# The SSM's second layer with weights stationary and slots moving, its result turned back on TensorE

### What is the reference?

```python
norm = _layernorm(x) * (1.0 + scale[:, None]) + shift[:, None]
norm = jnp.where(m, norm, 0.0)
fwd = _ssm_fallback(norm, ssm_w1, ssm_b1, ssm_w2, ssm_b2)     # gelu(u @ w1 + b1) @ w2 + b2
bwd = jnp.flip(_ssm_fallback(jnp.flip(norm, axis=1), bwd_w1, bwd_b1, bwd_w2, bwd_b2), axis=1)
ssm_out = jnp.where(m, fwd + bwd, 0.0)
x = x + gate_msa[:, None] * ssm_out
ff_ada = jax.nn.silu(t) @ ffada_w + ffada_b
shift_mlp, scale_mlp, gate_mlp = jnp.split(ff_ada, 3, axis=1)
ff_norm = _layernorm(x) * (1.0 + scale_mlp[:, None]) + shift_mlp[:, None]
h = jax.nn.gelu(ff_norm @ ff_w1 + ff_b1, approximate=True)    # 512 -> 1024
ff_out = h @ ff_w2 + ff_b2                                    # 1024 -> 512
return x + gate_mlp[:, None] * ff_out
```

### Which lines change?

In the SSM's layer 2 a 128x128 block of weights becomes the stationary operand and the 288 slots of the hidden values the moving one: for each step `m` four blocks of output features, three products each, into four banks of PSUM. The result has features on partitions. ScalarE copies two banks and VectorE two into `xhat`; TensorE turns them back into `ps_o[0..2]` by 12 transposes behind the first step of tile 2's layer 1; and VectorE adds the bias behind its work on that step.

```diff
--- before.py
+++ after.py
@@ -145,6 +145,7 @@
         again, again_raw, again_hi, again_lo, again_in, again_stored = (
             sem("again"), sem("again_raw"), sem("again_hi"), sem("again_lo"), sem("again_in"), sem("again_stored"))
         centred, x3_fixed = sem("centred"), sem("x3_fixed")
+        so_copied, so_turned = sem("so_copied"), sem("so_turned")
         spread_ready, parts_done, parts_ready = sem("spread_ready"), sem("parts_done"), sem("parts_ready")
 
         class Pipe:
@@ -506,6 +507,9 @@
                 cut(y_hi[:, k, :], ps_x[k % 2][:, :]).then_inc(b.y_hi_ready, 1)
                 if k < M - RING - 3:
                     cut_ring(M + RING + 3 + k)
+            act.wait_ge(a.o_summed, 1)
+            for f in range(K // 2):
+                cut(xhat[:, f, 0:CAP], ps_o[f][:, 0:CAP]).then_inc(so_copied, 1)
             for t in (2, 3):
                 cut_hidden(b, t, b1_b, ACT.Gelu_apprx_tanh)
                 if t < LAST:
@@ -749,9 +753,12 @@
             low_hidden(a, 0, between_a, CAP)
             low_input(b, 2)
             dve.wait_ge(a.o_summed, 1)
-            dve.wait_ge(b2_summed, 1)
-            for g in range(G):
+            for f in range(K // 2, K):
+                nc.vector.tensor_copy(xhat[:, f, 0:CAP], ps_o[f][:, 0:CAP]).then_inc(so_copied, 1)
+
+            def ssm_row(g):
                 n = GROUP[g]
+                dve.wait_ge(so_turned, g + 1)
                 nc.vector.tensor_tensor(ssm_rows[0:n, g, :], ps_o[g][0:n, :], b2_a[0:n, :], ALU.add
                                         ).then_inc(a.out_ready, 1)
 
@@ -765,6 +772,10 @@
                 nc.vector.tensor_tensor(to, to, over[:, j, :], ALU.add).then_inc(x3_fixed, 1)
 
             def between_2(m):
+                if m == 0:
+                    dve.wait_ge(b2_summed, 1)
+                    for g in range(G):
+                        ssm_row(g)
                 if m == 4:
                     dve.wait_ge(x_in[2], DMA)
                     gate_over(0)
@@ -1017,17 +1028,29 @@
                 pe.wait_ge(ring_lo_ready, M + m + 1)
                 pe.wait_ge(a.h_lo_ready, m + 1)
                 cut_hi, cut_lo = ring_hi[:, (M + m) % RING, :], ring_lo[:, (M + m) % RING, :]
-                for g in range(G):
-                    n = GROUP[g]
-                    hi, lo, to = h_hi[:, m, P * g:P * g + n], h_lo[:, m, P * g:P * g + n], ps_o[g][0:n, :]
-                    nc.tensor.matmul(to, hi, cut_hi, start=(m == 0), stop=False)
-                    nc.tensor.matmul(to, hi, cut_lo, start=False, stop=False)
-                    last = nc.tensor.matmul(to, lo, cut_hi, start=False, stop=(m == M - 1))
+                for f in range(K):
+                    if m == 0 and f == K - 1:
+                        pe.wait_ge(b.out_ready, 2 * J)
+                    part = slice(P * f, P * f + P)
+                    hi, lo, to = h_hi[:, m, 0:CAP], h_lo[:, m, 0:CAP], ps_o[f][:, 0:CAP]
+                    nc.tensor.matmul(to, cut_hi[:, part], hi, start=(m == 0), stop=False)
+                    nc.tensor.matmul(to, cut_hi[:, part], lo, start=False, stop=False)
+                    last = nc.tensor.matmul(to, cut_lo[:, part], hi, start=False, stop=(m == M - 1))
                 last.then_inc(a.o_summed if m == M - 1 else ring_used, 1)
                 if m in TURN_AFTER:
                     turn_chunk(b, 2, TURN_AFTER.index(m))
 
-            layer1(b, 2)
+            def turn_ssm(m):
+                if m == 0:
+                    pe.wait_ge(so_copied, K)
+                    for g in range(G):
+                        n = GROUP[g]
+                        for f in range(K):
+                            last = nc.tensor.transpose(ps_o[g][0:n, P * f:P * f + P], xhat[:, f, P * g:P * g + n],
+                                                       ident)
+                        last.then_inc(so_turned, 1)
+
+            layer1(b, 2, turn_ssm)
             pe.wait_ge(a.out_ready, G)
             layer2(b, 2, lambda k: turn_chunk(b, 3, k), LATE_TURN_AFTER)
             layer1(b, 3)
```

### Where does the old version spend its time?

How to read it: one execution, slowest core, us unless ns; L and a number is a source line. 1 busy time by engine, 2 the same in 40 slices (tenths; PEclk the granted TensorE clock), 3 DMA queues, 4 the chain that set the end, 5 groups by cost and what they waited for, 6 DMA issues and landing times.

```text
span 259.7 us, 2992 instructions; the slowest of 8 cores (254.5 to 259.7 us)
## 1 busy us (share of the span) xinstructions
PE 246.2 (95%) x1159; PEld 195.1 (75%) x1159; DVE 131.4 (51%) x241; ACT 85.7 (33%) x146; POOL 64.9 (25%) x64
## 2 busy tenths in 40 slices
PE   5969999999959999999999999999999999999992
PEld 4727788448748888887789777788888888888892
DVE  6877332428992942296227612323899255326231
ACT  3116777330001144451118934053400115340000
POOL 5213889302020050009007973060020000000000
PEclk9999998899997988999999999999999999999999
DMA  6999999889000366000040260211000003000111
GB/s 150 293 346 311 261 363 262 268 205 297 29 0 3 162 187 228 3 0 0 11 150 1 103 222 3 82 45 46 3 0 0 0 3 163 0 0 3 73 51 48
DMA packets 11924, 28.39 MB, mean 109 GB/s; under 512 B 1108, under 2 KB 2404, under 8 KB 10880
## 3 DMA queue, kind: packets, MB, share of 16 engines
q1 hardware_dynamic: 11216, 26.81, 32.5%
q0 software_dynamic: 512, 1.12, 1.9%
q10 hardware_dynamic: 176, 0.21, 0.3%
HBM read 22.82 MB, written 5.83 MB: 110 GB/s over the span
## 4 chain that ended last, share of the span: by engine, by line
PE 79%; DMA 8%; DVE 8%; POOL 2%; issue 1%; SPq 1%; ACT 0%; DVEq 0%; ACTq 0%
PE ps_h L940 12%; PE ps_h L942 12%; PE ps_h L941 12%; PE ps_o L948 9%; PE ps_o L950 9%; PE ps_o L949 9%; DMA early<-in_L_cond_ffada_w 4%; DMA x_sb<-in_x 4%; PE ps_o L1023 2%; PE ps_x L914 2%; PE ps_o L1024 2%; PE ps_o L1025 2%; DVE stats L555 2%; PE ps_h L1011 1%; PE ps_h L1013 1%
## 5 line engine op out<-in xcount | busy, mean ns | idle before, releaser
L588 DVE TENSOR_TENSOR h_lo<-whole,h_hi 128x512 fp32r<-128x512 f32 (+1 forms) x40 | 27.3, 682 | 63.8 <-ACT h_hi L445 63.7
L940 PE MATMUL ps_h<-y_hi,w_hi 128*128 128x512 f32 x128 | 51.5, 402 | 0.0
L942 PE MATMUL ps_h<-y_hi,w_lo 128*128 128x512 f32 x128 | 51.3, 401 | 0.0
L941 PE MATMUL ps_h<-y_lo,w_hi 128*128 128x512 f32 x128 | 51.3, 400 | 0.0
L948 PE MATMUL ps_o<-w_hi,h_hi 128*128 128x512 f32 (+1 forms) x128 | 51.2, 400 | 0.0
L950 PE MATMUL ps_o<-w_hi,h_lo 128*128 128x512 f32 (+1 forms) x128 | 49.6, 387 | 0.0
L949 PE MATMUL ps_o<-w_lo,h_hi 128*128 128x512 f32 (+1 forms) x128 | 49.5, 387 | 0.0
L444 ACT ACTIVATE whole<-ps_h,b_all 128x512 f32<-128x512 f32 (+1 forms) x40 | 26.1, 653 | 63.6 <-PE ps_h L942 55.5
L940 PEld LDWEIGHTS ps_h<-y_hi,w_hi 128*128 128x128 f32 x128 | 25.0, 196 | 5.4
L942 PEld LDWEIGHTS ps_h<-y_hi,w_lo 128*128 128x128 f32 x128 | 25.0, 195 | 5.2
L941 PEld LDWEIGHTS ps_h<-y_lo,w_hi 128*128 128x128 f32 x128 | 25.0, 196 | 5.1
(11 more groups left out here) (139 smaller groups left out, 300.4 us busy)
## 6 DMA issues: line engine op xcount, KB each, us to landing
raw<-in_L_cond_ff_w SPq DMA_DIRECT2D x3, 1024.0 KB, 14.4
x_sb<-in_x SPq DMA_DIRECT2D x3, 1024.0 KB, 7.3
out<-x_sb SPq DMA_DIRECT2D x3, 1024.0 KB, 4.1
early<-in_L_cond_ffada_w SPq DMA_DIRECT2D x4, 512.0 KB, 11.1
raw<-in_L_cond_ada_w SPq DMA_DIRECT2D x2, 1024.0 KB, 11.0
raw<-in_L_cond_ssm_w SPq DMA_DIRECT2D x2, 1024.0 KB, 10.1
raw<-in_L_cond_bwd_w SPq DMA_DIRECT2D x2, 1024.0 KB, 9.0
x_sb<-in_x SPq DMA_DIRECT2D x2, 512.0 KB, 6.2
```

The lines of the kernel that those rows point to most:

```text
L588: nc.vector.tensor_tensor(h_lo[:, m, 0:width], whole[:, m % 2, 0:width], h_hi[:, m, 0:width].bitcast(F32), ALU.subtract).then_inc(pipe.h_l ...
L940: nc.tensor.matmul(to, cut_hi, hi, start=(k == 0), stop=False)
L941: nc.tensor.matmul(to, cut_hi, lo, start=False, stop=False)
L942: last = nc.tensor.matmul(to, cut_lo, hi, start=False, stop=(k == K - 1))
```

### How long did it take before?

| | before |
|---|---|
| time, median of 3 runs (range) | 259.24 us (258.98 to 260.58) |
| profiled execution: its own time / span of the slowest core | 261.48 us / 259.7 us |
| spans of the 8 cores | 254.5 to 259.7 us |
| TensorE busy (share of the span) | 246.2 us (95%) |
| VectorE / ScalarE / GpSimd busy | 131.4 / 85.7 / 64.9 us |
| chain that ended last: TensorE / DMA / VectorE | 79% / 8% / 8% |

### What did the forecast say?

TensorE was taken to bound the kernel around the change, running almost without a gap; -3.6 us of steps and +1.3 us of transposes gave -2.3 us, with 0.1 us more in hand: 259.2 becomes 256.8 us, between 255.7 and 258.2.

### Faster or slower?

New time over old: 0.9917, so faster.

| | before | after |
|---|---|---|
| time, median of 7 runs (range) | 259.54 us (258.87 to 260.58) | 257.14 us (257.00 to 257.70) |
| ratio of after to before | | 0.9917, 95% interval 0.9897 to 0.9936 |
| span of the slowest core in the profiled execution | 259.7 us | 255.3 us |
| TensorE matmuls | 1159 | 1195 |

The medians lie 2.4 us apart; the ratio gives 0.8%, which is 2.2 us (interval 1.7 to 2.7 us). The two profiled executions lie 4.4 us apart, more than the times. TensorE reaches the changed stage 2.1 us earlier in the one after (144.13 for 146.26 us), ahead of anything that was changed; the core profiled before had a lower granted TensorE clock there, 0.84 from 90 to 100 us, where the one after has 1.00. In the stage itself both read 1.00.

The account below looks back on a forecast made before the run.

Parts of the forecast that it names:

- The size of a step: SSM's layer 2: a step falls from 2.07 to 1.57 us; seven steps gain 3.5 us, by the stage's length maybe 3.8.
- The first step saves nothing: SSM's layer 2: the second step starts when GpSimd has delivered its weights, at 149.09 us, so the first gains nothing.
- The transposes that turn the result back: Added on TensorE's path: 12 transposes cost 1.3 us, from four that take 0.44 us.
- The copies out of PSUM are hidden: ScalarE and VectorE copies, about 0.5 us each, fall under the 2.7 us of the first layer-1 step.
- GpSimd's later weights about 1.5 us ahead of need: SSM's layer 2: later weights come some 1.5 us early by estimate, so the shorter steps do not meet them.
- The bias additions come later, and nobody minds: VectorE: 1.88 us of additions come some 1 us later; their first reader, 13.7 us after them, keeps over 10 us.
- The way to a slower kernel: Layer 2: 24 more weight loads pace products at about 0.19 us, giving 262.1 us; slower by over 1%: chance 0.03.
- in hand: 0.1 us more saving, added in the forecast to the sum of -2.3 us.

### Why the time fell by 0.8%, step by step

The main cause: the SSM's layer 2 moves fewer columns through TensorE, which works there nearly without a gap. The layer has eight steps. A step was 9 products of 512 columns, each 0.23 us after the last, also where only 32 slots were stationary. It is now 12 products of 288 columns, 0.13 us apart. The seven steps behind the first, with four groups of transposes between them, went from 16.65 to 13.08 us, 3.57 us less. With 384 columns to each of the 96 products, which makes as many columns as before, the same stretch took 16.64 us and the kernel 261.04 us, 0.6% more than the kernel before: the form alone brings nothing.

- **The size of a step.** The prediction took 0.13 us a product from layer 1 of the SSM, which already issued products of 288 columns, and forecast a saving of 3.5 to 3.8 us for the stage. It measured 3.57 us. This step held.
- **The first step saves nothing,** since the second starts when GpSimd has delivered its weights. It held as well. TensorE's wait for GpSimd behind the first step grew from 0.6 to 1.1 us on every core. A memset of 1.8 us on GpSimd, put in front of the next weight slice, makes this wait: with it moved behind the last slice the wait was gone. The change then saved 4.06 us of the whole stage on the trace in place of 3.56 us, and 3.0 us of the time in place of 2.4 us.
- **The transposes that turn the result back, 1.3 us on TensorE.** They took 1.31 us. Without them the second step of tile 2's layer 1 started 2.73 us after the first, with them 4.05 us: they are fully on the path. Sum: -3.57 + 1.31 = -2.26 us for 2.4 us between the medians (2.2 us by the ratio, interval 1.7 to 2.7 us).
- **The copies out of PSUM are hidden** under the first step of tile 2's layer 1. They took 0.7 to 0.8 us a pair and ended 1.7 us before the transposes started. With the transposes put ahead of that step, TensorE waited 0.9 us for them and the kernel took 258.16 us, 1.0 us more.
- **GpSimd's later weights about 1.5 us ahead of need.** This was too generous for the first of them. GpSimd delivers three slices from 145.64 to 149.41 us. The one for the third step is there at about 148.1 us and is needed at 148.65 us, 0.5 us later; the next leads by 1.2 us and only the later ones by more than 1.5 us. No wait came of it, so it did not show in the time.
- **The bias additions come later, and nobody minds.** Against the stage's second step they moved 1.08 us later (16.69 us after its start before, 17.77 us after). The time left until their first reader went from 13.7 to 10.4 us, of which by estimate some 4 us are margin behind the store and the gather; the reader did not wait.
- **The way to a slower kernel: weight loads that pace the products at 0.19 us.** It did not come. That figure was the duration of a load in the profile (188 ns), and a duration is not a pace. With 128 moving columns the products started 0.11 us apart at full clock, so whatever sets that floor, a load of 128 stationary columns can be had every 0.11 us. 288 columns at 0.13 us lie just above it. The Trainium skill, in "TensorE: Matmul & The Clock Gate", section "LDWEIGHTS (loading the stationary operand)", gives a load as its columns over 1.2 in ns; that makes 107 ns for 128 columns, an estimate. The 0.11 us measured here agrees with it, but that the load sets the floor is not shown.

The forecast of 256.8 us lies 0.3 us from the 257.14 us measured, and that is the starting value: the kernel before was taken at 259.2 us and has a median of 259.54 us over seven runs. The saving forecast, 2.4 us, is the one between the medians. That it agrees to 0.1 us is in part luck: 0.1 us of it stood in the forecast "in hand", without a source, and the measured saving is known only to some 0.5 us.

### What carries over to other kernels?

When two layouts of the same product differ in the number of moving columns, count columns over all products (here 72 x 512 against 96 x 288), price each by the spacing of starts that the trace shows for that very width, and expect less than in proportion below the width at which the spacing meets its floor (here 0.11 us, somewhere under 288 columns). Look for the first wait behind the shortened stage, since it takes back what was saved ahead of it: here moving one memset on another engine was worth over half as much as the change itself (1.4 us on the trace, 1.8 us by the times, for 2.4 us). Work that must follow the stage, as the turning back, need cost only its own time (1.31 us here) if an independent step stands between the result and it; without that step it cost 1.0 us more.

### What did the runs show of the hardware that was not expected?

- A product's spacing has a floor: 0.23 us at 512 columns, 0.17 at 384, 0.13 at 288, and 0.11 us at 128, where a line through the first three would give about 0.06 us. A stationary block of 32 columns instead of 128 did not shorten the spacing, neither of 512-column products (0.23 us for both) nor of the transposes, which move 128 columns (0.11 us for both). But the first product of 128 columns behind those of 288 was followed after 0.06 us, so the 128 columns alone do not take 0.11 us. Whether the weight load sets the floor stays open.
- With narrow products the clock fell. With 128 columns for 288, and a wait of 1.3 to 1.4 us for 1.1 us behind the first step, seven of eight cores went from 1.00 to 0.50 of the clock, that is from 2.4 to 1.2 GHz, for 20 to 24 us, and the kernel took 266.86 us where the changed one takes 257.14 us. Core 1, with the same program, the same wait and the clock kept at 1.00, had a span of 251.8 us, the slowest core 265.1 us. This is one execution; whether the narrow products or the longer wait made the clock fall was not separated. The clock also fell behind a wait without such a stream, where the wait was longer: between 73 and 77 us in the changed kernel TensorE waits 2.6 us behind 512-column products on seven cores, and on five of these the clock then went to 0.50, for 3 to 4 us, on two it did not. It stayed at 1.00 on the eighth core, whose wait there was 1.5 us, and on all cores behind the 1.1 us in the changed stage.
- A wait of TensorE costs more than its idle time in the profile: 1.37 us for a wait shown as 1.09 us, and 0.87 us for one shown as 0.60 us, since the idle time is counted from the modelled end of the last product (0.16 us after the next could have started) and the second product behind the wait starts about 0.1 us later than usual.
